# Scan front re-scheduled, Softplus composed from Abs, Exp and Ln, and three drive buffers for five

## The edit

- The Softplus of delta is composed: ScalarE evicts the projection with its bias to `dv1` (Identity), then Abs and Exp(-x) into `da1`, then Ln(1 + x) on `da1`; VectorE adds max(dv1, 0) and `da1` into `delta`. Each of these last four works on 128x1024.
- The gate z is evicted by Silu straight from PSUM, at step 11 of a block, instead of by Identity at step 3 and a Silu over SBUF at step 7.
- The convolution, the `xc` part and the projections behind it come one step earlier, `u` one step later, and the output projection and the bias of the block before come two steps earlier.
- The layer-norm statistics of a block come at -3 instead of -9 (step 13 instead of 7 of the block before), and GpSimd's part at -3 instead of -2. Two of its small operations move to VectorE.
- `DRIVE_SLOTS` goes from 5 to 3.
- The parts of block 0 in the expert stage are placed anew.

```diff
-DRIVE_SLOTS = 5
+DRIVE_SLOTS = 3
...
+        dv1 = sb("dv1", [P, 2, BLK], F32)
+        da1 = sb("da1", [P, 2, BLK], F32)
...
-        MF_PE = {22: ("turn",), 24: ("x",), 25: ("z",), 28: ("db",), 29: ("dt",), 30: ("u",)}
-        MF_ACT = {22: ("apply",), 23: ("hi",), 24: ("x",), 25: ("z", "tap"), 27: ("xc", "gate"), 28: ("db",),
-                  29: ("dt",), 30: ("u",)}
-        MF_DVE = {21: ("stats",), 26: ("conv0",), 27: ("conv1",), 31: ("du",)}
+        MF_PE = {22: ("turn",), 25: ("x",), 28: ("db",), 29: ("dt", "z"), 30: ("u",)}
+        MF_ACT = {22: ("apply",), 23: ("hi",), 25: ("x", "tap"), 27: ("xc",), 28: ("db",), 29: ("dt", "z"),
+                  30: ("abs", "ln", "u")}
+        MF_DVE = {21: ("stats",), 26: ("conv0",), 27: ("conv1",), 31: ("delta", "du")}
...
-        FRONT_PE = [(0, "turn"), (1, "x"), (2, "z"), (8, "db"), (10, "dt"), (12, "u")]
-        FRONT_ACT = [(-1, "apply"), (0, "hi"), (2, "x"), (3, "z"), (3, "tap"), (7, "xc"), (7, "gate"), (8, "db"), (11, "dt"), (12, "u")]
-        FRONT_DVE = [(-9, "stats"), (4, "conv0"), (5, "conv1"), (13, "du")]
-        FRONT_POOL = [(-2, "ln")]
-        RING_FRONT = [(0, "turn"), (1, "x"), (2, "z"), (3, "tap"), (8, "db"), (10, "dt"), (12, "u")]
-        EARLIEST = -9
-        POST_Y, POST_PE, POST_DVE, POST_POOL = 3, 9, 8, 10
-        FW_ACT, FW_POOL = {4: 0, 5: 1, 14: 2}, {5: 0, 6: 1, 15: 2}
+        FRONT_PE = [(0, "turn"), (1, "x"), (7, "db"), (9, "dt"), (11, "z"), (13, "u")]
+        FRONT_ACT = [(-1, "apply"), (0, "hi"), (2, "x"), (2, "tap"), (6, "xc"), (7, "db"), (9, "dt"), (10, "abs"),
+                     (11, "z"), (12, "ln"), (13, "u")]
+        FRONT_DVE = [(-3, "stats"), (3, "conv0"), (4, "conv1"), (12, "delta"), (13, "du")]
+        FRONT_POOL = [(-3, "ln")]
+        RING_FRONT = [(0, "turn"), (1, "x"), (2, "tap"), (7, "db"), (9, "dt"), (11, "z"), (13, "u")]
+        EARLIEST = -3
+        POST_Y, POST_PE, POST_DVE, POST_POOL = 3, 7, 6, 8
+        FW_ACT, FW_POOL = {3: 0, 4: 1, 14: 2}, {4: 0, 5: 1, 15: 2}
...
-                    act.activation(sz1[b % 2][:, j, :], scan_bank("in", b, 2 + j)[:, :], ACT.Identity,
+                    act.activation(sz1[b % 2][:, j, :], scan_bank("in", b, 2 + j)[:, :], ACT.Silu,
                                    bias=C("in1_b", 2 + j)).then_inc(S["c_in_read"], 1)
...
-            elif part == "gate":
-                act.wait_ge(S["c_in_read"], 4 * b + 4)
-                act.activation(sz1[b % 2][:, :, :], sz1[b % 2][:, :, :], ACT.Silu).then_inc(S["sz_ready"], 1)
...
-            else:
-                if b >= 2:
-                    act.wait_ge(S["decay_done"], NS1 * (b - 1))
-                    act.wait_ge(S["delta_ready"], 2 * (b - 1))
+            elif part == "dt":
                 for m in range(2):
                     act.wait_ge(S["c_dt_filled"], 2 * b + m + 1)
-                    act.activation(delta[:, b % 2, m, :], scan_bank("dt", b, m)[:, :], ACT.Softplus,
+                    act.activation(dv1[:, m, :], scan_bank("dt", b, m)[:, :], ACT.Identity,
                                    bias=C("dt1_b", m)).then_inc(S["c_dt_read"], 1)
+            elif part == "abs":
+                act.wait_ge(S["c_dt_read"], 2 * b + 2)
+                o.did(act.activation(da1[:, :, :], dv1[:, :, :], ACT.Abs))
+                o.wait()
+                abs_done[b] = o.did(act.activation(da1[:, :, :], da1[:, :, :], ACT.Exp, scale=-1.0))
+            else:
+                act.wait_ge(S["act_order"], abs_done[b])
+                act.activation(da1[:, :, :], da1[:, :, :], ACT.Ln, bias=one[:, 0:1]).then_inc(S["dt_lnd"], 1)
...
                 for i in range(TPB):
-                    ins = dve.bn_aggr(ln_mv[:, i, :], ln_st[:, i, :])
-                ins.then_inc(S["ln_var"], 1)
+                    o.did(dve.bn_aggr(ln_mv[:, i, :], ln_st[:, i, :]))
+                o.wait()
...
+                o.did(dve.tensor_scalar(ln_ve[:, 1, :], ln_mv[:, :, 0], -1.0, None, ALU.mult))
+                o.wait()
+                dve.tensor_scalar(ln_ve[:, 0, :], ln_mv[:, :, 1], EPS, None, ALU.add).then_inc(S["ln_var"], 1)
...
+            elif part == "delta":
+                dve.wait_ge(S["dt_lnd"], b + 1)
+                if b >= 2:
+                    dve.wait_ge(S["decay_done"], NS1 * (b - 1))
+                    dve.wait_ge(S["drive_done"], NS1 * (b - 1))
+                o.did(dve.scalar_tensor_tensor(delta[:, b % 2, :, :], dv1[:, :, :], 0.0, da1[:, :, :], ALU.max, ALU.add))
...
             if n == 0:
-                act.wait_ge(S["c_dt_read"], 2 * b + 2)
+                act.wait_ge(S["delta_ready"], 2 * b + 2)
...
             pool.wait_ge(S["ln_var"], LN_C + b + 1)
-            o.did(pool.tensor_scalar(ln_ve[:, 0, :], ln_mv[:, :, 1], EPS, None, ALU.add))
-            o.wait()
             o.did(pool.tensor_tensor(ln_rs[:, 0, :], ln_ve[:, 0, :], mhalf[:, 0:TPB], ALU.pow))
             o.wait()
-            o.did(pool.tensor_tensor(ln_ve[:, 1, :], ln_mv[:, :, 0], ln_rs[:, 0, :], ALU.mult))
-            o.wait()
-            pool.tensor_scalar(ln_nb[:, :], ln_ve[:, 1, :], -1.0, None, ALU.mult).then_inc(S["ln_rstd"], 1)
+            pool.tensor_tensor(ln_nb[:, :], ln_ve[:, 1, :], ln_rs[:, 0, :], ALU.mult).then_inc(S["ln_rstd"], 1)
```

More of the change, by code:

```diff
@@ L330, in build @@
             s_filled yt_filled yb_filled gate_filled out_filled conv_hist dt_done
-            sz_ready cs_done eb_done conv_done y2_done y_var y_rstd cs_saved nx_ready parts_rest
+            dt_lnd cs_done eb_done conv_done y2_done y_var y_rstd cs_saved nx_ready parts_rest
             parts_mid qk_evac qk_filled v_done v_filled parts_done inner_ready parts_saved v_ones blank_ready
@@ L1734, in scan_bank, with scan_index @@
             return (scan_fill0 if b == 0 and kind != "out" else scan_fill1).bank(kind, b, j)
-        def scan_free(act, kind, b, j):
-            fill = scan_fill0 if b == 0 else scan_fill1
+        def scan_index(kind, b, j):
+            fill = scan_fill0 if b == 0 and kind != "out" else scan_fill1
             n = fill.at[kind, b, j]
-            if n >= len(fill.banks):
-                act.wait_ge(*fill.emptied(*fill.names[n - len(fill.banks)]))
+            return fill.emptied(*fill.names[n - len(fill.banks)]) if n >= len(fill.banks) else None
         def scan_take(pe, kind, b, j):
@@ L1801, in scan_front_act @@
                     act.wait_ge(S["c_in_read"], 4 * b + j + 1)
-                    scan_free(act, "cv", b, j)
+                    n = scan_index("cv", b, j)
+                    if n is not None:
+                        act.wait_ge(*n)
                     act.activation(scan_bank("cv", b, j)[:, :], cin1[:, j, 0:BLK], ACT.Identity,
@@ L1834, in scan_front_act @@
                                bias=C("xdB_b")).then_inc(S["c_db_read"], 1)
-            else:
-                if b >= 2:
-                    act.wait_ge(S["decay_done"], NS1 * (b - 1))
-                    act.wait_ge(S["delta_ready"], 2 * (b - 1))
+            elif part == "dt":
                 for m in range(2):
                     act.wait_ge(S["c_dt_filled"], 2 * b + m + 1)
-                    act.activation(delta[:, b % 2, m, :], scan_bank("dt", b, m)[:, :], ACT.Softplus,
+                    act.activation(dv1[:, m, :], scan_bank("dt", b, m)[:, :], ACT.Identity,
                                    bias=C("dt1_b", m)).then_inc(S["c_dt_read"], 1)
+            elif part == "abs":
[6 more added lines that the diff above has]
+                act.activation(da1[:, :, :], da1[:, :, :], ACT.Ln, bias=one[:, 0:1]).then_inc(S["dt_lnd"], 1)
         conv1_at = {}
+        abs_done = {}
         def scan_front_dve(o, dve, b, part):
@@ L1869, in scan_front_dve @@
                             ins.then_inc(S["conv_done"], 1)
-            else:
-                if b >= 2:
-                    dve.wait_ge(S["drive_done"], NS1 * (b - 1))
-                dve.wait_ge(S["c_dt_read"], 2 * b + 2)
+            elif part == "delta":
[4 more added lines that the diff above has]
+                o.did(dve.scalar_tensor_tensor(delta[:, b % 2, :, :], dv1[:, :, :], 0.0, da1[:, :, :], ALU.max, ALU.add))
+            else:
+                o.wait()
                 for m in range(2):
@@ L1969, in scan_y_dve @@
                 n = o.did(dve.scalar_tensor_tensor(bank[j][:, :], u[:, j, :], C("d1", j), bank[j][:, :], ALU.mult, ALU.add))
-            dve.wait_ge(S["sz_ready"], b + 1)
             for j in range(2):
```

## The computation

```python
xz = x @ in_proj_w + in_proj_b
xc, z = jnp.split(xz, 2, axis=-1)
xc = silu(depthwise_conv(xc, conv_w) + conv_b)            # 4 taps, causal
dBu = xc @ x_proj_w + x_proj_b
delta_s, B, u = jnp.split(dBu, [d_state, 2 * d_state], axis=-1)   # d_state 16
delta = jax.nn.softplus(delta_s @ dt_proj_w + dt_proj_b)
deltaA = jnp.exp(delta[..., None] * A)                    # A = -(1..16)
deltaB_u = delta[..., None] * B[:, :, None, :] * u[..., None]
h = deltaA_t * h + deltaB_u_t                             # over time, for each state
y = h.sum(-1) + u * D
return (y * silu(z)) @ out_proj_w + out_proj_b
```

## Baseline

| | |
|---|---|
| median of 3 runs | 1341.9 us (1340.04 to 1344.5) |
| the profiled execution's own time | 1340.04 us, span 1338.3 us |
| mean granted TensorE clock | 0.964 |
| TensorE matmul busy | 1172.8 us (88%) |
| VectorE busy | 890.2 us (67%) |
| ScalarE busy | 745.3 us (56%) |
| GpSimd busy | 282.6 us (21%) |

### One profiled run, no edit

How to read it: one execution, slowest core, us unless ns; L and a number is a source line. 1 busy time by engine, 2 the same in 40 slices (tenths; PEclk the granted TensorE clock), 3 DMA queues, 4 the chain that set the end, 5 groups by cost and what they waited for, 6 DMA issues and landing times.

```text
span 1338.3 us, 15954 instructions
## 1 busy us (share of the span) xinstructions
PE 1172.8 (88%) x5776; PEld 590.3 (44%) x5776; DVE 890.2 (67%) x1676; ACT 745.3 (56%) x1100; POOL 282.6 (21%) x212
## 2 busy tenths in 40 slices
PE   4768877788999999999999999999978889779998
PEld 2444444433333333333333266655533334337776
DVE  4666765888788788887864264343439998973443
ACT  3656643444545565455678854445648667425554
POOL 3222332200000000000001120100039888840000
PEclk9779988999999999999999999999989999889999
DMA  2222267334200000000000031211113322200000
GB/s 97 62 63 64 60 112 117 85 49 91 29 1 1 1 1 1 2 1 1 1 1 26 20 109 37 95 56 40 48 63 111 118 100 84 102 1 1 8 8 17
DMA packets 52111, 62.98 MB, mean 47 GB/s; under 512 B 7864, under 2 KB 42304, under 8 KB 49984
## 3 DMA queue, kind: packets, MB, share of 16 engines
q1 hardware_dynamic: 52032, 61.95, 17.4%
HBM read 51.05 MB, written 4.46 MB: 41 GB/s over the span
## 4 chain that ended last, share of the span: by engine, by line
PE 53%; DVE 18%; POOL 8%; ACT 6%; issue 5%; DVEq 0%; POOLq 0%; ACTq 0%
DVE mx L1134 9%; PE psum L1222 8%; PE psum L1505 8%; PE psum L1192 7%; PE psum L1122 6%; POOL drive L1933 6%; PE psum L385 5%; PE psum L387 5%; PE psum L386 5%; DVE hst L1955 2%; ACT probs L1206 2%; ACT psum L1893 1%; PE psum L521 1%; PE psum L1195 1%; PE psum L1237 1%
## 5 line engine op out<-in xcount | busy, mean ns | idle before, releaser
L1206 ACT ACTIVATE probs<-psum 128x1024 f32<-128x1024 f32 (+1 forms) x320 | 288.5, 938 | 215.5 <-PE psum L1195 107.2
L1134 DVE TENSOR_REDUCE mx<-psum 128x1 f32<-128x512 f32 (+3 forms) x640 | 345.3, 602 | 63.9 <-PE psum L1122 49.6
L1122 PE MATMUL psum<-kz,qa 128*128 128x512 bf16 (+3 forms) x640 | 193.3, 354 | 36.5 <-DVE mx L1134 22.7
L1192 PE MATMUL psum<-qa,kz 128*128 128x512 bf16 (+1 forms) x640 | 184.7, 363 | 4.8 <-ACT probs L1206 2.5
L1222 PE MATMUL psum<-probs,v 128*32 128x512 f32 (+3 forms) x1280 | 149.9, 541 | 0.1
L1523 DVE TENSOR_TENSOR hid<-hid,gate_bc 128x1024 f32<-128x1024 f32 x64 | 79.0, 1242 | 106.6 <-ACT hid L1515 105.0
L1933 POOL TENSOR_TENSOR drive<-du,b_bc 128x1024 f32<-128x1024 f32 x64 | 148.7, 2359 | 1.4 <-issue 1.4
L1884 PE MATMUL psum<-hst,ident 128*128 128x512 f32 x256 | 122.8, 625 | 20.4 <-DVE u L1973 14.1
L1515 ACT ACTIVATE hid<-psum,cols 128x512 f32<-128x512 f32 x128 | 84.7, 688 | 75.6 <-PE psum L387 75.3
L1122 PEld LDWEIGHTS psum<-kz,qa 128*128 128x128 bf16 x640 | 60.9, 98 | 139.3 <-DVE mx L1134 85.9
L1955 DVE TENSOR_TENSOR_SCAN hst<-psum,hlast,drive 128x512 f32<-128x512 f32 x96 | 115.1, 1262 | 8.6 <-ACT psum L1893 5.0
(11 more groups left out here) (284 smaller groups left out, 1803.1 us busy)
## 6 DMA issues: line engine op xcount, KB each, us to landing
b_bc<-b_rows SPq DMA_DIRECT2D x16, 1024.0 KB, 4.7
cs_bc<-cs_rows SPq DMA_DIRECT2D x16, 512.0 KB, 6.5
gate_bc<-gate_rows SPq DMA_DIRECT2D x32, 256.0 KB, 3.2
ew_raw<-experts_dram SPq DMA_DIRECT2D x8, 512.0 KB, 3.6
qk_part_rows<-qk_parts SPq DMA_DIRECT2D x8, 384.0 KB, 2.6
qa<-qk_part_rows SPq DMA_DIRECT2D x48, 64.0 KB
kz<-qk_part_rows SPq DMA_DIRECT2D x96, 32.0 KB
fw_raw<-net_dram SPq DMA_DIRECT2D x11, 256.0 KB, 2.7
```

The source lines that it names most:

```text
L1122: ins = pe.matmul(out[:, 0:w], qa[:, b, h // 2, i * P:(i + 1) * P], kz[:, h // 8, c, h % 8, 0:w], start=True, stop=not last, skip_group_ch ...
L1134: dve.tensor_reduce(mx[:, 4 * i + h % 4, c:c + 1], fill_bank("mx", k, n)[:, 0:w], AX.X, ALU.max).then_inc(S["mx_read"], 1)
L1192: ins = pe.matmul(out[:, lo:], kz[:, h // 8, kt // TPB, h % 8, kt % TPB * P:(kt % TPB + 1) * P], qa[:, b, h // 2, lo:], start=True, stop=n ...
L1206: act.activation(probs[:, st % 2, hh, :, lo:], s_pair[n % 2][:, :, lo:], ACT.Exp, scale=SCALE).then_inc(S["p_done"], 1)
```

## Measured

Run time went up by 1.4%.

The changed kernel took 1360.45 us in the median of 4 runs (1356.52 to 1361.59), the kernel before 1340.99 us beside it. The ratio is 1.014, with a 95% interval of 1.0124 to 1.0157: about 19 us slower, outside the predicted range of 1343 to 1359 us.

The account below looks back on a forecast made before the run. The prediction took VectorE to set the scan stage's pace and summed 4.8 us added work, -3 removed waits, +1.5 table-load idle, +5 waits for GpSimd and 0 for the expert stage to +8.3 us: 1350 us, range 1343 to 1359.

Parts of the forecast that it names:

- VectorE sets the pace in the scan stage: Scan stage: VectorE is busy 178 of 193 us, GpSimd 166, ScalarE 125, so VectorE sets the pace.
- VectorE gets 4.8 us more work: Scan stage, blocks 1 to 3: max-and-add about 1.3 us plus two tiny operations about 0.3 us, three times: +4.8 us.
- The pair of loads for the Silu of z, with Ln around, brings back the idle of Softplus and 0 to 3 us more; 1.5 taken: Scan step 11: table loads bring back VectorE's 1.44 us idle a block, more if Ln has its own table; +1.5 us.
- -3 us for the waits that go away: Scan stage: VectorE idle of 1.10 us twice behind z's eviction and about 1 us at old xc and gate parts goes.
- GpSimd loses its lead at step 13, +5 us: Layer-norm part waits for VectorE's statistics; VectorE then waits about 2.5 us and part of weight split, blocks 2 and 3.
- Three buffers suffice: Scan stage: three drive buffers hold about 7 us of GpSimd's lead, expected to be enough; no time added.
- The expert stage has room: Expert stage: it has room for the parts moved there, 0 us.
- The other side, 1337 us by Exp and Ln sharing a table: Scan stage: z's evictions stop blocking ScalarE, Exp and Ln share a table, GpSimd's norm hides; 1337 us, faster 0.07.

## Afterwards

### Why the prediction had the direction and missed the size

The change made the kernel 1.4% slower, 1360.45 against 1340.99 us; the forecast was +8.3 us and 1350 us, with 1359 us as the upper end. The largest single cause is a new pair of table loads on ScalarE. The kernel before computed the Silu of z directly behind that of xc, inside xc's own pair of loads; the changed kernel computes it at step 11, with a load of 1.28 us before and one behind it, and directly after it comes the pair around Ln at step 12, six loads a block in place of four. With the Silu of z replaced by Identity in the changed kernel and nothing moved, the scan stage fell from 210.2 to 201.7 us and the ratio from 1.014 to 1.0073: 8.5 of the 21.1 us added to the stage. The other two causes are the composed Softplus, which alone added 8.0 us to the stage of the kernel before with 3 buffers, and the late layer-norm statistics, without which the stage of the changed kernel was 5.2 us shorter. The three come to 21.7 us against the 21.1 measured; they were measured in different kernels, so that they add up this closely may be chance.

With Ln replaced by Identity as well, the stage fell to 195.9 us and the ratio to 1.004. Both pairs together thus cost 14.3 of the 210.2 us. Ln's pair stands in place of Softplus's own pair, behind which the kernel before lost 4.6 us of VectorE's time, so by difference about 10 of the 21.1 us are table loads; no run took Softplus's own pair away.

Step by step:

- **VectorE sets the pace in the scan stage.** Right. The stage holds all of the loss, 189.1 to 210.2 us, and VectorE's busy time (+7.4 us) and idle time (+13.7 us) add up to it.
- **VectorE gets 4.8 us more work.** Nearly right by the operations: three times 1.23 us for max-and-add (the operation that puts the parts of Softplus together) and 0.34 us for two small operations twice, 4.4 us. Missed was that such an operation can be held by GpSimd: in block 2 the same max-and-add took 3.39 us, since a drive (GpSimd's product for one step) of 2.35 us had started 0.05 us before it. That is 2.2 us more, and the profile books it as busy time.
- **The pair of loads for the Silu of z, with Ln around, brings back the idle of Softplus and 0 to 3 us more; 1.5 taken.** This step failed. One pair was priced as coming back in place of one, and the case that Ln has a table of its own was allowed 3 us at most. But Ln did need a load of its own, so two pairs follow each other on an engine that leads by two states at most: between the decays (ScalarE's Exp) of steps 11 and 13 the changed kernel had four loads, 5.1 us, and left VectorE 2.71 us idle behind the first pair and 1.11 behind the second. In three blocks it was 10.4 us of idle against 4.6, +5.8 and not +1.5. Taking out the loads of the Silu of z alone gave back 8.5 us, as the max-and-add of block 2 then began ahead of the drive and was not held either.
- **-3 us for the waits that go away.** The waits did go: 3.5 us behind the evictions of z and xc are not in the profile after. Eight small ones for ScalarE between steps 3 and 11, 3.3 us in all, stand where one of 0.3 us was, and waits for TensorE grew by 1.2 us. The net was +0.7 us and not -3; the step counted the removed waits and did not ask which parts moved next to each other.
- **GpSimd loses its lead at step 13, +5 us.** Right in mechanism and a little small. GpSimd stood 11.3 us for the statistics, and VectorE then waited 2.44 and 1.21 us for drives in block 0, 2.45 and 1.03 us in block 1: 7.1 us. With the statistics put back VectorE was idle 11.7 us less, these 7.1 us among them, but busy 6.4 us longer, from operations held by GpSimd's drives; the stage was 5.2 us shorter.
- **Three buffers suffice.** Right: the kernel before with 3 buffers took 1.0012 times as long (0.9997 to 1.0026), with a stage of 189.2 us. The changed kernel was run with 3 buffers only; with the statistics put back it had no wait for a drive.
- **The expert stage has room.** Right within about 1 us: Gelus of the last unit began 16.1 us after the eviction of delta's projection and not 11.3, yet TensorE's last eight matmuls there started only 0.4 us late, and the projection of z, which now stands behind that of delta, began 1.89 us after it, where the matmul that followed before began after 1.32 us.
- **The other side, 1337 us by Exp and Ln sharing a table**, had its condition refuted by the trace: Ln was loaded three times in the stage, each time with Exp loaded back behind it. The Trainium skill's page "ScalarE: Activation LUTs", section "Table sets: the hidden batching unit", names a set that holds both exp and ln, so that going from one to the other needs no switch; here the loads around Ln were made all the same, and the measurement decides.

The sum with the measured terms: 4.4 + 2.2 of VectorE's work and its being held, +5.8 idle behind tables, +7.1 drives, 3.3 - 3.8 small waits, +1.2 TensorE: 20.2 of the 21.1 us. How much of the composed Softplus is its loads, and how much its passes, is not settled apart. In the kernel before with 3 buffers the composition alone added 8.0 us to the stage, with no more loads than before: 3.7 us of VectorE's work and 4.3 us of idle. There 2.1 us of Abs and Exp a block stood in front of Ln, and about 3 us of idle a block replaced 1.44. Putting the statistics late in the kernel before, alone, was not tried.

### What to carry to other kernels

Before adding or moving an activation function, list ScalarE's functions in program order, count the switches of table, and compare each stretch between two operations that feed the pacing engine with the lead in buffers: with two buffers of decay, the pair around Ln left VectorE no idle time in two of three blocks when two decays stood directly in front of it, 1.1 us when an eviction of 1.25 us stood between these two, and with the pair around the Silu of z in that place the two pairs together left 4.1 and 3.7 us in the first two blocks. A part that one engine computes for another belongs as many steps ahead as the other engine leads, or that lead is lost there. And before moving a small operation from GpSimd to VectorE, look at what GpSimd runs at that moment: two operations of 0.17 us took 1.25 and 2.23 us when they met a drive.

### What the runs showed of the hardware

A VectorE operation can be stretched by a GpSimd operation that runs beside it. In the changed kernel max-and-add over 128x1024, both inputs in SBUF, took 1.23 us with GpSimd idle and 3.39 us behind a drive of 2.35 us, ending 1.09 us behind it. In the changed kernel with the layer-norm statistics put back to step 7, an operation on 128x4 elements took 1.25 and 2.23 us for 0.17 when it fell into a drive, and ended 0.03 us behind it each time:

```profile
1076.51 4.68 POOL L1948 TENSOR_TENSOR drive<-du,b_bc 128x1024 f32<-128x1024 f32 x2
...
1078.78 0.17 DVE L1865 TENSOR_SCALAR ln_ve<-ln_mv 128x4 f32<-128x4 f32 x1
1078.99 2.23 DVE L1867 TENSOR_SCALAR ln_ve<-ln_mv 128x4 f32<-128x4 f32 x1
```

The two drives run from 1076.51 to 1081.19 us; the second small operation ends at 1081.22 us. It goes the other way too: with Softplus composed in the kernel before and 3 buffers, a GpSimd operation on 128x4 elements that met max-and-add took 1.08 us and 0.23 elsewhere. And with the Silu of z taken out of the changed kernel, a max-and-add that began 0.11 us ahead of a drive took its 1.23 us, and the drive 3.33 us and not 2.35: which of the two began first decided which was held. Not every overlap did it: with Softplus composed in the kernel before, a max-and-add that began inside a GpSimd power on 128x4 elements (1.04 us) took its 1.23 us. The scans, which read decay from PSUM and only the drive from SBUF, kept their 1.2 us beside the same drives. The Trainium skill's page "SBUF — State Buffer", section "SBUF: two separate sides", states such a rule: VectorE and GpSimd share a pair of ports under an exclusive lock, which a VectorE operation in a 2-port mode, or one with two SBUF inputs against a GpSimd operation that reads SBUF, has to take; the one that starts first keeps it and the other waits for the whole instruction. The ends of the operations that met a drive agree with it, 0.03 and 1.09 us behind the drive; the one beside the power does not. In which mode the small operations ran, the rows do not show.
